# The first layer of a four-layer kernel: loops unrolled, one semaphore for each sequence's load, and the order of work on four engines laid out anew

### Which function is being tuned?

```python
q, k, v = h @ Wq * 32**-0.5, h @ Wk, h @ Wv          # h = layernorm(x); 4 heads
gk = log_sigmoid(h @ gk_w1 @ gk_w2 + gk_b2) / 16
def step(S, inp):                                    # scan over the 256 rows
    q_t, k_t, v_t, g_t = inp
    S = S * jnp.exp(g_t)[..., None] + k_t[..., None] * v_t[..., None, :]
    return (S, jnp.einsum('bhk,bhkv->bhv', q_t, S))
g = h @ Wg
o = o * rsqrt(mean(o * o) + EPS) * g_norm_w * (g * sigmoid(g))
x = x + o.reshape(B, L, 256) @ Wo
```

### What does the change do?

The program touches `gla_phase` alone. Operations, tiles, PSUM banks and double buffers are the same. Each unit's load has a semaphore of its own, and all 16 loads are issued without a wait between them, then the weights of the later layers. The loops are written out. Each engine runs rounds n = 0, 1, 2, ...; in a round every group of operations works on its own unit, n less an offset. The shared helpers for steps on one engine are gone: each step has a semaphore.

```diff
-    UNITS, CH = 16, 2
+    UNITS, CH = SEQ, 2
...
-            def load(n, j):
-                sp.dma_start(x[:, bass.ds(n * CH, CH), :], x_dram[bass.ds(n, 1)].rearrange("s (c p) d -> p (s c) d", p=P)
-                             ).then_inc(s_x[j], 16)
-            for j in range(2):
-                load(j, j)
-            with sp.Fori(0, UNITS // 2 - 1) as i:
-                for j in range(2):
-                    sp.wait_ge(s_x[j], 16 * i + 16)
-                    load(2 * i + 2 + j, j)
+            for u in range(UNITS):
+                sp.dma_start(x[:, u * CH:u * CH + CH, :], x_dram[u:u + 1].rearrange("s (c p) d -> p (s c) d", p=P)
+                             ).then_inc(s_x[u], 16)
             load_later_weights(sp)
-            with sp.Fori(0, UNITS) as n:
-                sp.wait_ge(s_x1, n + 1)
-                sp.dma_start(x1_dram[bass.ts(n, 1)].rearrange("s (c p) d -> p (s c) d", p=P),
...
         @block.tensor
...
+            for n in range(UNITS + 7):
+                if 0 <= n - 3 < UNITS:
+                    u = n - 3
+                    pe.wait_ge(s_ktok, u + 1)
+                    nc.tensor.matmul(u_ps, ktok[u % 2][:, :], v[u % 2][:, 0, :], start=True, stop=True).then_inc(s_u, 1)
+                if 0 <= n - 4 < UNITS:
+                    u = n - 4
+                    pe.wait_ge(s_am, u + 1)
+                    for ch in range(CH):
+                        for hd in range(4):
+                            nc.tensor.matmul(o_ps(ch)[:, 64 * hd:64 * hd + 64], am[u % 2][:, ch, hd, :], v[u % 2][:, ch, 64 * hd:64 * hd + 64],
+                                             start=(ch == 0 and hd == 0), stop=False, skip_group_check=True)
+                    nc.tensor.matmul(o_ps(1), qt[u % 2][:, P:256], S[u % 2][:, :], start=False, stop=True, skip_group_check=True).then_inc(s_o, 1)
+                if 0 <= n - 2 < UNITS:
+                    u = n - 2
+                    if u > 0:
+                        pe.wait_ge(s_S, u)
+                    nc.tensor.matmul(q_ps, wqk[:, 0:P], hT[u % 2][:, :], start=True, stop=True)
+                    nc.tensor.matmul(k_ps, wqk[:, P:256], hT[u % 2][:, :], start=True, stop=True).then_inc(s_qk, 1)
+                if 0 <= n - 7 < UNITS:
+                    u = n - 7
+                    pe.wait_ge(s_oT, u + 1)
+                    for ch in range(CH):
+                        for half in range(2):
+                            last = nc.tensor.matmul(out_ps[:, P * ch:P * ch + P], oT[u % 2][:, ch, P * half:P * half + P], won[:, half, :],
+                                                    start=(half == 0), stop=(half == 1))
+                    last.then_inc(s_out, 1)
+                if 0 <= n - 3 < UNITS:
+                    u = n - 3
+                    pe.wait_ge(s_qx, u + 1)
+                    for ch in range(CH):
+                        last = nc.tensor.matmul(a_ps(ch), kt[u % 2][:, P * ch:P * ch + P], qx[u % 2][:, ch, :, :], start=True, stop=True)
+                    last.then_inc(s_a, 1)
+                if n < UNITS:
+                    u = n
+                    pe.wait_ge(s_h, u + 1)
+                    if u > 0:
+                        pe.wait_ge(s_zm, u)
+                    for ch in range(CH):
+                        last = nc.tensor.transpose(hT_ps[:, P * ch:P * ch + P], h[u % 2][:, ch, :], C["ident"])
+                    last.then_inc(s_hTt, 1)
+                if 0 <= n - 1 < UNITS:
+                    u = n - 1
+                    if u > 0:
+                        pe.wait_ge(s_vv, u)
+                    for ch in range(CH):
+                        last = nc.tensor.matmul(v_ps[:, 256 * ch:256 * ch + 256], hT[u % 2][:, P * ch:P * ch + P], wvg[:, 0:256], start=True, stop=True)
+                    last.then_inc(s_v, 1)
+                if 0 <= n - 2 < UNITS:
+                    u = n - 2
+                    pe.wait_ge(s_qt, u + 1)
+                    nc.tensor.transpose(kt_ps, kt[u % 2][:, 0:P], C["ident"]).then_inc(s_ktT, 1)
+                if n < UNITS:
+                    u = n
+                    pe.wait_ge(s_hT, u + 1)
+                    nc.tensor.matmul(z_ps, w12[:, :], hT[u % 2][:, :], start=True, stop=True).then_inc(s_z, 1)
+                if 0 <= n - 6 < UNITS:
+                    u = n - 6
+                    pe.wait_ge(s_on, u + 1)
+                    if u > 0:
+                        pe.wait_ge(s_x1, u)
+                    for ch in range(CH):
+                        for half in range(2):
+                            last = nc.tensor.transpose(oT_ps[:, ch, P * half:P * half + P], on[u % 2][:, ch, P * half:P * half + P], C["ident"])
+                    last.then_inc(s_oTt, 1)
+                if n < UNITS:
+                    u = n
+                    if u > 0:
+                        pe.wait_ge(s_gc, u)
+                    for ch in range(CH):
+                        last = nc.tensor.matmul(g_ps[:, 256 * ch:256 * ch + 256], hT[u % 2][:, P * ch:P * ch + P], wvg[:, 256:512], start=True, stop=True)
+                    last.then_inc(s_g, 1)
```

More of the change, by code:

```diff
@@ L141, in gla_phase @@
         sem = PhaseSemaphores(nc, ctx, "gla_")
-        each = lambda name, shape: [sb(f"{name}{j}", shape) for j in range(2)]
+        each = lambda names, shape: ([sb(f"{name}{j}", shape) for j in range(2)] for name in names.split())
         x = sb("x", [P, UNITS * CH, D])
@@ L147, in gla_phase @@
         w12, won = sb("w12", [P, P]), sb("won", [P, 2, D])
[L149 to L162, removed]
+        st, = each("st", [P, CH, 6])
+        mv, = each("mv", [P, CH, 2])
+        ve, rs, nmean, nm = each("ve rs nmean nm", [P, CH])
+        h, = each("h", [P, CH, D])
+        hT, za, ze, zl, zm, zg, cum, dl, dc, eq, ek, qt, kt = each("hT za ze zl zm zg cum dl dc eq ek qt kt", [P, L])
+        dm, dS = each("dm dS", [P, 1])
+        v, gc, ge, gl, gs, gg, sq, og, on = each("v gc ge gl gs gg sq og on", [P, CH, 256])
+        ktok, = each("ktok", [P, P])
+        S, = each("S", [P, 256])
+        am, = each("am", [P, CH, 4, P])
+        qx, = each("qx", [P, CH, 4, P])
+        ss, sv, rr = each("ss sv rr", [P, 8])
+        oT, = each("oT", [P, CH, 256])
         ps = ctx.enter_context(nc.psum_tensor("gla_ps", [P, 8, 512], F32))
@@ L168, in gla_phase @@
         a_ps = lambda c: ps[:, 4 + c, :]
-        o_ps = ps[:, 6, :]
-        oT_ps, out_ps = ps[:, 7, :], ps[:, 7, 0:256]
+        o_ps, o_all = lambda c: ps[:, 6, 256 * c:256 * c + 256], ps[:, 6, :].rearrange("p (c e) -> p c e", c=CH)
+        oT_ps, out_ps = ps[:, 7, :].rearrange("p (c e) -> p c e", c=CH), ps[:, 7, 0:256]
         two_chunks = lambda a: a.rearrange("p (c e) -> p c e", c=CH)
-        s_w, s_w12, s_w12c, s_won, s_qz = (sem(k) for k in (
-            "weights_loaded", "w12_product", "w12_copied", "won_ready", "qx_zeroed"))
@@ L175, in gla_phase @@
[L175 to L202, removed]
+        s_w, s_w12, s_w12c, s_won, s_qz, s_st = (sem(k) for k in (
+            "weights_loaded", "w12_product", "w12_copied", "won_ready", "q_spread_zeroed", "x1_stored"))
@@ new lines, in gla_phase @@
+        s_sx, s_sm, s_h, s_hTt, s_hT, s_z, s_za, s_ze, s_zl, s_zm = (sem(k) for k in (
+            "x_stats", "x_norm_ready", "normed", "hT_psum", "hT_copied", "gate_product", "gate_abs", "gate_exp", "softplus", "gate_min"))
+        s_zg, s_cum, s_dl, s_dc, s_dS, s_ek, s_qk, s_qt, s_kt, s_ktT = (sem(k) for k in (
+            "log_gate", "log_gate_sums", "decay_centred", "decay_ready", "state_decay", "decay_exp", "qk_product", "q_decayed", "k_decayed", "k_transposed"))
+        s_ktok, s_v, s_vv, s_g, s_gc, s_ge, s_gl, s_gs, s_gg, s_u = (sem(k) for k in (
+            "k_copied", "v_product", "v_copied", "g_product", "g_clamped", "g_exp", "g_ln", "g_sigmoid", "g_silu", "state_product"))
@@ L204, in gla_phase @@
+        s_S, s_qx, s_a, s_am, s_o, s_sq, s_ss, s_rr, s_og, s_on = (sem(k) for k in (
+            "state_ready", "q_spread", "scores", "scores_masked", "o_product", "o_squared", "o_sums", "o_rstd", "o_gated", "o_normed"))
+        s_oTt, s_oT, s_out, s_x1, s_xst, s_ve, s_rs, s_sv = (sem(k) for k in (
+            "oT_psum", "oT_copied", "out_product", "x1_ready", "x_sums", "x_variance", "x_rstd", "o_variance"))
+        s_x = [sem(f"x_loaded{u}") for u in range(UNITS)]
         block = ctx.enter_context(nc.Block())
@@ L207, in _ @@
         def _(sp):
-            def load(n, j):
-                sp.dma_start(x[:, bass.ds(n * CH, CH), :], x_dram[bass.ds(n, 1)].rearrange("s (c p) d -> p (s c) d", p=P)
-                             ).then_inc(s_x[j], 16)
-            for j in range(2):
-                load(j, j)
-            with sp.Fori(0, UNITS // 2 - 1) as i:
-                for j in range(2):
-                    sp.wait_ge(s_x[j], 16 * i + 16)
-                    load(2 * i + 2 + j, j)
+            for u in range(UNITS):
+                sp.dma_start(x[:, u * CH:u * CH + CH, :], x_dram[u:u + 1].rearrange("s (c p) d -> p (s c) d", p=P)
```

(255 more changed lines are left out.)

77 lines of the change are left out of this document (removed).

### What does the profiler show before the change?

How to read it: one execution, slowest core, us unless ns; L and a number is a source line. 1 busy time by engine, 2 the same in 40 slices (tenths; PEclk the granted TensorE clock), 3 DMA queues, 4 the chain that set the end, 5 groups by cost and what they waited for, 6 DMA issues and landing times. The chain is left out here.

```text
span 926.5 us, 18588 instructions
## 1 busy us (share of the span) xinstructions
PE 712.4 (77%) x5024; PEld 598.1 (65%) x5024; DVE 604.5 (65%) x2219; ACT 573.4 (62%) x1495; POOL 486.1 (52%) x702
## 2 busy tenths in 40 slices
PE   2888888875999982699705887897499999539991
PEld 2666666654777761699604776776477777329991
DVE  2566666652788873277716899888258888625773
ACT  3577777753777760566326888888367777327760
POOL 3255555541366653077755677665226666403775
PEclk9799999996999995799957999999789999659996
DMA  3910000001110013566130000000121100056631
GB/s 123 332 55 12 11 11 11 12 18 50 60 35 34 34 36 80 163 183 178 41 108 1 6 13 12 19 12 18 33 64 42 39 35 34 35 121 200 196 90 31
DMA packets 53126, 59.97 MB, mean 65 GB/s; under 512 B 5984, under 2 KB 43616, under 8 KB 52800
## 3 DMA queue, kind: packets, MB, share of 16 engines
q1 hardware_dynamic: 46192, 43.89, 16.4%
q0 software_dynamic: 5568, 13.54, 4.3%
q10 hardware_dynamic: 1296, 1.71, 0.7%
HBM read 39.28 MB, written 20.89 MB: 65 GB/s over the span
## 5 line engine op out<-in xcount | busy, mean ns | idle before, releaser
L1063 ACT ACTIVATE experts_hh<-experts_ps,experts_wst 128x128 f32<-128x128 f32 x312 | 83.0, 410 | 45.0 <-PE experts_ps L1006 45.0
L1006 PE MATMUL experts_ps<-experts_yT,experts_wst 128*128 128x128 f32 x624 | 78.4, 287 | 4.1 <-ACT experts_yT L1069 4.1
L1006 PEld LDWEIGHTS experts_ps<-experts_yT,experts_wst 128*128 128x128 f32 x624 | 76.3, 203 | 5.2 <-ACT experts_yT L1069 5.2
L727 POOL DMA_INDIRECT scratch_rows<-att_row,att_dest x64 | 65.8, 1029 | 25.0 <-issue 14.6
L1032 PE MATMUL experts_ps<-ffn_w,experts_hh 128*128 x624 | 73.2, 275 | 0.3 <-issue 0.2
L675 ACT ACTIVATE ffn_q_spread<-att_ps,ffn_weights 32x256 f32<-32x256 f32 x128 | 59.6, 465 | 19.6 <-PE att_ps L597 18.2
L1032 PEld LDWEIGHTS experts_ps<-ffn_w,experts_hh 128*128 128x128 f32 x624 | 71.2, 192 | 0.7 <-issue 0.7
L634 PEld LDWEIGHTS att_ps<-att_kT,ffn_q_spread 128*128 128x128 f32 x512 | 59.9, 192 | 12.0 <-issue 9.9
L634 PE MATMUL att_ps<-att_kT,ffn_q_spread 128*128 128x32 f32 x512 | 61.9, 275 | 2.0 <-ACT att_v L681 1.7
L717 POOL TENSOR_SCALAR att_ve<-att_mv 128x2 f32<-128x2 f32 x32 | 10.1, 317 | 81.5 <-DVE att_mv L797 81.5
L685 ACT ACTIVATE ffn_probs_spread<-att_ps 32x256 f32<-32x256 f32 x128 | 47.4, 371 | 6.1 <-PE att_ps L610 4.9
(11 more groups left out here) (270 smaller groups left out, 2357.2 us busy)
## 6 DMA issues: line engine op xcount, KB each, us to landing
experts_wst<-in_w1b_dram SPq DMA_DIRECT2D x34, 322.0 KB, 3.3
experts_row<-scratch_rows SPq DMA_DIRECT2D x78, 128.5 KB, 2.2
att_x<-x SPq DMA_DIRECT2D x64, 64.0 KB
ffn_w1b<-in_w1b_dram SPq DMA_DIRECT2D x1, 2576.0 KB, 14.8
gla_x<-in_x_dram SPq DMA_DIRECT2D x16, 128.0 KB, 2.1
ffn_w<-in_w_dram SPq DMA_DIRECT2D x1, 2048.0 KB, 8.7
x<-gla_x SPq DMA_DIRECT2D x16, 128.0 KB, 1.8
rk_x<-x_rows SPq DMA_DIRECT2D x16, 128.0 KB, 2.5
```

Source lines behind the costliest of these rows:

```text
L727: G_.indirect_dma_start(F["scratch_rows"], bass.IndirectOffsetOnAxis(ap=dest[dj][:, t:t + 1], axis=0), row[dj][:, t, :], None).then_inc(s_ ...
L1006: last = nc.tensor.matmul(hh_ps[j][:, P * f:P * f + P], wst[n % STAGES][j][:, P * f:P * f + P], yT[:, j, :], start=True, stop=True)
L1063: last = nc.scalar.activation(hh[k][:, j, f, :], hh_ps[j][:, P * f:P * f + P], ACT.Relu, bias=w[j][:, DF + f:DF + f + 1])
```

### How fast was the old version?

| what | value |
|---|---|
| median of 3 runs | 927.47 us |
| the profiled execution | 928.28 us |
| its span in the trace | 926.5 us |
| first layer: first statistics, last addition to x | 10.3 us, 210.4 us |
| busy in the whole span: PE, DVE, ACT, POOL | 712.4, 604.5, 573.4, 486.1 us |
| granted TensorE clock, mean | 0.9 |

### Did it help?

New time over old: 0.959, so faster.

The changed kernel takes 891.12 us (median of 4 runs, 888.85 to 893.23), the kernel before 929.39 us beside it (4 runs): the ratio is 0.959, 95% interval 0.9545 to 0.9636, 38 us less. The forecast was 913 us, in a range that began at 899.

A forecast was written before the change was run, and what follows sets the result against it. The prediction took TensorE as the nearest bound, at 9.75 us of work per unit. Saved periods (-15 us) and a cost of 1 us summed to about -14 us: 913 us, between 899 and 927.

The forecast's parts named there:

- nearly without a stall: TensorE in the first layer's steady part: stalls of 1.6 us per unit almost vanish, the period falling from 11.38 us.
- TensorE's busy time: First layer's steady part: 17.14 us busy of 20 read as 9.75 us of TensorE work per unit, the nearest bound.
- a period of 10.0 us: First layer's steady part: one unit expected every 10.0 us or so, in place of 11.38, with 0.25 us for waits.
- some eleven full periods: First layer: eleven full periods each save 1.4 us, giving back 15 us.
- filling and draining: First layer's ends: eight rounds per unit, not five; first unit 25 us later, drain some 25 us shorter in turn.
- The loads: Start of the first layer: sixteen loads at once may hold back the layer's weights by 1 or 2 us.
- The way to slower: First layer: a wait keeps 11.4 us, three added rounds cost about 7 us each, half hidden: 938 us; slower, chance 0.12.

### Why was the prediction right on the way and wrong on the size?

The prediction said that the new order lets TensorE run nearly without a stall in the first layer, and that about 14 us are won. The first is right, the second far too small: 38 us were won (929.39 to 891.12 us, ratio 0.959, interval 0.9545 to 0.9636).

**The main cause.** In the old body each engine waits for a result that another has made just before. The waits close a circle: ScalarE's exponentials stand behind its normalisation, which waits 2.16 us for GpSimd's share of the statistics; GpSimd waits for VectorE's statistics, these stand behind work that needs TensorE's products, those wait for ScalarE's copies, and the copies stand behind the spreading of q, which needs the exponentials of the unit before. That circle, and no engine's work, set 11.38 us for a unit: ScalarE, VectorE and GpSimd are busy at most 14.51 us of 20, and with one product computed twice, 0.87 us more work for TensorE per unit, the kernel before took 926.41 us against 927.67 us, nothing more. The new order puts work on other units between each result and its use, and TensorE shows no wait in the steady part: 9.05 us a unit. The same doubled product there costs 13.4 us, near the full 16 x 0.87 = 13.9 us. That the order does it and not the written-out loops or the early loads is shown from both sides: with those two alone the old order took 924.32 us, 3.4 us less than before; and in the changed kernel one transpose of TensorE, set ahead of three groups of matmuls so that it stands closer behind the product whose result it needs, brought 923.94 us, 32.8 us of the gain gone, with a wait of 1.71 us in each round.

A part of what the order removes is a collision. In the old order GpSimd's power for the statistics mostly starts with VectorE's scan and takes 1.24 us in place of 0.72. With the loops written out there was one body in which GpSimd came 0.3 us ahead (at 118.22 us, the scan at 118.54): the power took 0.86 us, and that body was 10.32 us long in place of 11.06. So some 0.7 us of the 2.33 us that a unit gained seem to hang on which of the two comes first; it was not tested by itself.

**The step that failed: TensorE's busy time was taken for its least time.** The prediction reckoned 17.14 us of 20 as 9.75 us of TensorE's work per unit, and expected a period of 10.0 us. But the listed durations of matmuls overlap the next group's start. Three groups that follow each other without a wait, in the timeline of the kernel before:

```profile
110.17 0.59 PE L275 MATMUL gla_ps<-gla_hT,gla_weights 128*128 128x256 f32 x2
...
110.60 0.59 PE L276 MATMUL gla_ps<-gla_hT,gla_weights 128*128 128x256 f32 x2
...
111.03 1.05 PE L281 MATMUL gla_ps<-gla_won,gla_oT 128*128 128x128 f32 x8
```

Each of the first two is listed with 0.59 us, and the next starts 0.43 us later; the changed kernel has the same. After a stall the tail of the last group still counts as busy, so busy time hides part of each stall (the product with the state is listed with 0.65 us, though in the changed kernel the next group starts 0.49 us later): the old body had 11.38 - 9.05 = 2.33 us of them, not 1.6. The expected 10.0 us was 0.95 us too high: 0.70 us from the busy time, 0.25 us left for waits that did not come. That is 15 us for 16 units. The trace of before would have given the bound: its groups that are followed without a wait make 6.5 us by their starts, and the others, sized by groups of the same shape, bring it to about 9.0 us (an estimate). The Trainium skill, in Perfetto Trace Analysis, section Identifying the Most-Contended Engine, says that the busy share of matmuls is not a good measure of how close a kernel is to roofline, because pipelined instructions look smaller in the trace. The warning holds here, the direction does not: with 0.59 us listed for 0.43 us the groups look longer, and the busy time came out too high.

**The second step that failed: only eleven periods were counted.** The prediction gave the saving to "some eleven full periods" and let filling and draining cancel. But each of the 16 units passes through every group once, whether in a full round or not; the doubled product, too, cost the changed kernel nearly 16 times its 0.87 us. The layer took 200.1 us = 16 x 11.38 + 18.0 before and takes 161.4 us = 16 x 9.05 + 16.6. The five units left out are 5 x 1.4 = 7 us. So 7 + 15 us of the 24 that are missing (38 won, 14 forecast) come from these two steps. (This is a reckoning over one profiled execution of each kernel; the old bodies that are written out have 11.06 us, so the 18.0 us are no measured time of filling.)

**Filling and draining.** The prediction feared that eight rounds per unit and no longer five let the first unit come out 25 us later, and expected the drain to give that back. The sum came out near that (18.0 to 16.6 us by the reckoning above), but by luck, for the parts did not: the first unit is only 4.4 us later. Rounds with little work are short, and TensorE's granted clock from 10 to 40 us is 1.00 in place of 0.86. The clock seems the smaller part: the old order with the doubled product had 1.00 there too, and its first unit came out 43.9 us after the first statistics, in place of 45.7.

**The loads.** In the prediction sixteen loads at once were to hold back the layer's weights by 1 to 2 us. The first matmul that needs them starts at 9.50 us, 0.2 us later than before.

**The way to slower.** The prediction's rival was that some wait keeps the period at 11.4 us. The kernel with the one transpose set earlier shows that this is real: 10.98 us a unit. In the order as it was laid out, no such wait is left on TensorE in the steady part.

What stays open: of the new order only one group was moved back, and of the old one only one group was moved ahead (VectorE's statistics, 920.58 us, 7.1 us less), so the share of the other moves is not known; and the loops were not run apart from the loads.

### What carries over to other kernels?

When every engine waits a little in each body and none is full, look for a cycle of waits and put work on other units between a result and its use; give the busiest engine an extra piece of work to see whether it is the limit at all. Take TensorE's least time from the distance of starts in stretches without waits, not from its busy share, and multiply a saving per unit by all units, not by the full rounds alone. The place of a single short instruction, on an engine that works in the order of its program, can cost most of what the whole plan gains: 32.8 of 38 us here.

### What did the runs show of the hardware that was not expected?

A scan on VectorE (the running sum of the gates, with two inputs in SBUF) and an operation on GpSimd hold each other up, and in most bodies the one that starts second pays. In the kernel before, the scan starts first. From its timeline:

```profile
110.95 0.69 DVE L435 TENSOR_TENSOR_SCAN gla_cum<-consts,gla_zg 128x256 f32<-128x256 f32 x1
110.96 1.24 POOL L378 TENSOR_TENSOR gla_rs<-gla_ve,consts 128x2 f32<-128x2 f32 x1
```

The scan took 0.69 us, and GpSimd's power of 128x2 took 1.24 us, where it is 0.72 us in the changed kernel. With the statistics moved to the head of VectorE's body, GpSimd's gg (the gate times its sigmoid, 128x512) started 0.36 us ahead of the scan, and the scan took 1.64 us: 0.95 us more in each body, on the path that sets the period, which may be why the move won so little. In the changed kernel the scan is 0.68 us again and gg pays, 1.62 us in place of 1.26, off TensorE's path. The Trainium skill, in SBUF — State Buffer, section Who interferes with whom, says that a VectorE instruction with two inputs in SBUF contends with a GpSimd instruction that reads SBUF, and that the order of issue decides which of them blocks; these three cases agree. One body differs: with the loops written out the power once started 0.32 us ahead of the scan, and the scan still took 0.69 us, the power 0.86. Which of the two pays must be read from the trace.
